# Blocks 12 to 15 of a routed expert layer in chunks of 3 and 1 in place of 2 and 2

## What was changed

Chunk 4 takes blocks 12 to 14 and chunk 5 block 15 alone. The tiles per chunk become 31, 31, 31, 31, 31 and 15 in place of 31, 31, 31, 31, 23 and 23, so 170 both times. Stages 10, 11 and 12 run 11, 12 and 18 tiles in place of 12, 14 and 19, and the tail 36 in place of 32. The table of chunk 4 is computed in the stage after block 14, which is stage 12, where it was stage 11 after block 13. On GpSimd the fill of chunk 4 comes after block 14's scatter, and block 9's gather, which stood there, moves behind the last fill. The fill of chunk 4 in stage 11 falls away by itself, since block 13 ends no chunk now.

```diff
-CHUNKS = ((0, 3), (3, 3), (6, 3), (9, 3), (12, 2), (14, 2))
+CHUNKS = ((0, 3), (3, 3), (6, 3), (9, 3), (12, 3), (15, 1))
...
-    3: ((10, 2, 13, 12), (11, 0, 13, 14), (12, 2, 6, 5)),
-    4: ((12, 7, 20, 14), (13, 0, 8, 9)),
-    5: ((13, 9, 31, 23),),
+    3: ((10, 2, 13, 11), (11, 0, 13, 12), (12, 2, 9, 8)),
+    4: ((12, 11, 20, 10), (13, 0, 20, 21)),
+    5: ((13, 21, 35, 15),),
...
             scatter(NBLK - 2, (0,))
             rstd_of(2 * NBLK)
             scatter(NBLK - 2, (1,))
-            gather(OWN)
+            fill(NCH - 2)
             scatter(NBLK - 1)
             fill(NCH - 1)
-            for blk in range(OWN + 1, NBLK):
+            for blk in range(OWN, NBLK):
                 gather(blk)
```

## The program it belongs to

```python
mod = (silu(c) @ wmod).reshape(32, 6, 1, 128)
sa, ca, ga, sb, cb, gb = (mod[:, i] for i in range(6))   # ga, gb kept away from zero
h = layernorm(x) * (1 + ca) + sa
x = x + ga * attn(h)        # a scan over the positions: position i attends to a window
                            # of the 64 values before it, which are outputs of the scan;
                            # then tanh(v) * h + h and a layer norm
h = layernorm(x) * (1 + cb) + sb
x = x + gb * ffn(h)

def ffn(h):                 # top 2 of 8 experts, gates by softmax
    logits = h @ router_w + router_b
    gates, idx = softmax(top_k(logits, 2))
    return sum(gate_e * (relu(h @ W1[e] + b1[e]) @ W2[e] + b2[e]) for the two e of each token)
```

## Where the time went without the edit

| | |
|---|---|
| time, median of 3 runs | 946.94 us (944.27 to 947.03) |
| the profiled execution: its time, its span | 945.58 us, 943.8 us |
| busy: PE, DVE, ACT, POOL | 682.6, 667.9, 399.5, 398.5 us |
| last scan stage (11) ends, by its last block of coefficients | 774.6 us |
| block 15's epilogue: attention statistics, hidden rows, slots | 782.8, 792.6, 807.9 us |
| statistics for the second rstd end; GpSimd begins that rstd | 790.80, 791.00 us |
| GpSimd between 797.6 and 816.3 us | idle, then eight gathers of block 9, then block 15's scatters |
| table of chunk 5, `over` to `first`, 16 operations | 808.00 to 812.00 us |
| the four parts of one tile on PE, in the steady part | 0.89 + 0.89 + 0.22 + 0.11 us |
| output stores, first issued to last issued | 912.86 to 937.99 us |
| PEclk: 800 to 840, 840 to 860, 860 to 900 us | 1.00, 0.83, 1.00 |

### Its profile

How to read it: one execution, slowest core, us unless ns; L and a number is a source line. 1 busy time by engine, 2 the same in 40 slices (tenths; PEclk the granted TensorE clock), 3 DMA queues, 4 the chain that set the end, 5 groups by cost and what they waited for, 6 DMA issues and landing times.

```text
span 943.8 us, 26145 instructions
## 1 busy us (share of the span) xinstructions
PE 682.6 (72%) x7916; PEld 606.9 (64%) x7916; DVE 667.9 (71%) x3275; ACT 399.5 (42%) x1412; POOL 398.5 (42%) x510
## 2 busy tenths in 40 slices
PE   2244224279797978887897988789698987999960
PEld 2233223268676866776786777677687877999950
DVE  5776659986978786888878688887858886314313
ACT  0371001236362644545362544436264554665640
POOL 6642265431221524633340544333253554375614
PEclk9556556569897987999697889879699898998985
DMA  5560001234251524444252435333353564677743
GB/s 162 152 177 1 4 28 38 63 87 122 53 148 22 149 79 122 126 113 126 53 157 69 133 103 142 96 105 111 89 154 100 152 178 124 176 204 192 220 122 88
DMA packets 116250, 107.09 MB, mean 113 GB/s; under 512 B 15921, under 2 KB 88561, under 8 KB 116114
## 3 DMA queue, kind: packets, MB, share of 16 engines
q1 hardware_dynamic: 99954, 81.94, 32.0%
q0 software_dynamic: 9920, 20.34, 7.4%
q10 hardware_dynamic: 6240, 3.15, 1.2%
HBM read 75.22 MB, written 27.26 MB: 109 GB/s over the span
## 4 chain that ended last, share of the span: by engine, by line
PE 50%; DVE 29%; POOL 6%; issue 6%; ACT 5%; DMA 2%; SPq 1%; ACTq 1%; POOLq 0%; DVEq 0%
PE ps_h L969 15%; PE ps_y L987 12%; PE ps_wide L922 6%; PE ps_wide L944 3%; PE ps_y L988 3%; PE ps_wide L937 3%; DVE prod L1447 2%; PE ps_scan L902 2%; PE ps_x L962 2%; DVE col L1454 2%; ACT hid L753 2%; DVE h_rows L1206 1%; DVE cross L1457 1%; DVE stats L1155 1%; ACT wgt L740 1%
## 5 line engine op out<-in xcount | busy, mean ns | idle before, releaser
L969 PE MATMUL ps_h<-x_T,w_cur 128*128 128x128 f32 x1360 | 203.5, 297 | 10.9 <-ACT hid L753 7.9
L969 PEld LDWEIGHTS ps_h<-x_T,w_cur 128*128 128x128 f32 x1360 | 180.9, 206 | 34.7 <-issue 25.4
L753 ACT ACTIVATE hid<-ps_h,b_sb 128x128 f32<-128x128 f32 x680 | 194.5, 374 | 10.6 <-issue 9.7
L987 PE MATMUL ps_y<-w_sb,hid 128*128 x1360 | 185.8, 280 | 13.2 <-ACT y_out L761 8.6
L987 PEld LDWEIGHTS ps_y<-w_sb,hid 128*128 128x128 f32 x1360 | 166.7, 193 | 22.4 <-issue 22.3
L595 POOL TENSOR_TENSOR rstd<-mv,eps_t 128x4 f32<-128x4 f32 x32 | 6.4, 201 | 352.0 <-DVE mv L1161 266.5
L608 POOL DMA_INDIRECT xs_dram<-h_rows,slots x128 | 126.8, 991 | 37.7 <-issue 37.4
L740 ACT ACTIVATE wgt<-cross 128x1 f32<-128x1 f32 (+3 forms) x192 | 60.8, 317 | 135.8 <-DVE cross L1459 82.2
L1445 DVE SCALAR_TENSOR_TENSOR prod<-wgt,cross 128x1 f32<-128x1 f32 (+3 forms) x192 | 33.0, 172 | 85.0 <-ACT wgt L740 78.6
L761 ACT ACTIVATE y_out<-ps_y 128x128 f32<-128x128 f32 x170 | 47.0, 276 | 107.0 <-PE ps_y L988 103.9
L631 POOL DMA_INDIRECT yc<-y_dram,y_slots x72 | 71.4, 992 | 42.9 <-DMA out_dram<-yc 22.2
(11 more groups left out here) (221 smaller groups left out, 1313.7 us busy)
## 6 DMA issues: line engine op xcount, KB each, us to landing
w_cur<-in_L_ffn_W_dram SPq DMA_DIRECT2D x170, 256.0 KB
xg<-xs_dram SPq DMA_DIRECT2D x170, 64.0 KB
y_dram<-y_out SPq DMA_DIRECT2D x170, 64.0 KB
x_sb<-in_L_attn_feature_dram SPq DMA_DIRECT2D x64, 64.0 KB
ring_rows<-v_rows SPq DMA_DIRECT2D x44, 64.0 KB
out_dram<-yc SPq DMA_DIRECT2D x36, 64.0 KB
w_sb<-in_L_ffn_W_dram SPq DMA_DIRECT2D x8, 256.0 KB, 4.1
xs_dram<-h_rows,slots POOLq DMA_INDIRECT x128
```

The costliest lines, as they stand in the source:

```text
L753: m = act.activation(hid[:, i % 2, f, :], ps_h[:, i % 2, 128 * f:128 * (f + 1)], ACT.Relu, bias=b1_sb[:, e, f:f + 1])
L969: m = pe.matmul(ps_h[:, i % 2, 128 * f:128 * (f + 1)], w1_cur[:, i % WRING, 128 * f:128 * (f + 1)], x_T[:, i % 2, :], start=True, stop=True)
L987: pe.matmul(ps_y[:, 0:128], hid[:, i % 2, f, :], w2_sb[:, e, f, :], start=(f == 0), stop=False)
```

## Forecast, written ahead of the run

The prediction took TensorE to be the limit near the end, followed by the last tile's store, gathers, combine and output stores. TensorE's +8.0 us less 6.9 us saved gave +1.1 us: 948.2 us, range 941.5 to 954.

## Measured

Slower: a run takes 1.6% more time than it did.

| | before | changed |
|---|---|---|
| time, median of 6 runs each | 946.34 us (943.72 to 951.02) | 961.23 us (960.25 to 965.38) |
| ratio, 95% interval | | 1.0165 [1.0133, 1.0197], 15.6 us |
| span of the profiled execution | 943.8 us | 959.5 us |
| busy PE, DVE, ACT, POOL | 682.6, 667.9, 399.5, 398.5 us | 689.0, 669.3, 401.6, 398.8 us |
| last scan stage ends | 774.6 us | 773.8 us |

TensorE ends 16.5 us later and the last gather is issued 15.6 us later, so the two traces alone leave open which of them made the 15.7 us of span.

A forecast was written before the change was run, and what follows sets the result against it.

The forecast's parts named there:

- The scan stages give 3.3 us back: Stages 10 and 11, 55.8 us each before, run three tiles fewer and lose chunk 4's table: 3.3 us gained for both.
- Chunk 4's table delays block 15's hidden rows by 3.6 us: In block 15's epilogue, sixteen small operations ahead of GpSimd's second rstd delay the hidden rows TensorE awaits, about 3.6 us.
- A break of about 4 us ahead of chunk 4, in exchange for the one ahead of chunk 5: Chunk 4 waits for eight scatters and eight fills, about 4 us; the 3.3 us break ahead of chunk 5 disappears.
- Three tiles behind the scan cost 6.6 us: The three tiles taken out of stages 10 and 11 run after the scan instead: +6.6 us.
- TensorE ends about 8 us later: End of the tile stream: -3.3 + 6.6 + 3.6 + 0.7, rounded up for longer full tiles, about 8 us later.
- Only block 15 is left to gather, 8 gathers instead of 16, 10 us less: After the last tile, only block 15's 8 gathers remain instead of 16, giving back 10 us at the end.
- 28 output stores cap the saving at 6.9 us: All 28 sync-queue output stores follow the last tile store, 18.2 us at 0.65 us each, before 25.1: saving cut to 6.9 us.

## Afterwards

### Why the prediction was wrong

The forecast was 948.2 us, about no change; the kernel went from 946.34 to 961.23 us, ratio 1.0165 [1.0133, 1.0197]. (The forecast's own sum, 946.94 + 1.1, gives 948.0 us.)

**Main cause.** After the change three of the last four blocks belong to chunk 4, and their gathers, like block 15's, start only when chunk 4's last tile is stored. GpSimd therefore issues 32 gathers in one row at the end, from 910.22 to 949.21 us, 1.25 us apart, where before only 16 were left, from 914.84 to 933.60 us. The last one is issued 15.6 us later, and from there to the end the span is unchanged (10.2 and 10.3 us). The row is what binds: with 16 of the 32 left out the time fell by 8.7 us, to 952.57 us; with products worth 5.3 us added on TensorE in the last six tiles it ended 24.7 us after the first gather instead of 18.4 us, and the 49.3 us from first gather to end stayed as they were; and with chunk 4's last tiles stored two ticks earlier the kernel took 956.37 us, 4.9 us less. Two things made the row's end so late: its length, and TensorE's late chunk 4, which set its start. TensorE's lateness is no small part: with only the three tiles moved behind the scan in the kernel before, and 16 gathers at its end as before, the kernel already took 8.2 us more.

Point by point:

- *The scan stages give 3.3 us back.* They gave 2.2 us (55.5 and 53.9 us in place of 55.8 twice). The sign was right, the size 1.1 us too large.
- *Chunk 4's table delays block 15's hidden rows by 3.6 us.* Right: counted from the end of stage 11 they came 3.6 us later (795.35 - 773.8 = 21.55 us, before 792.57 - 774.6 = 17.97 us). TensorE's wait for them grew from 1.9 to 4.7 us. That the size fits is partly luck: the table was counted as sixteen operations ahead of the statistics, for which the later table in the kernel before took 4.0 us; in the trace it is twenty, fifteen ahead of the last statistics, after which GpSimd's second rstd began 2.7 us later from the end of stage 11 than before, and five between the statistics and the hidden rows, which add the rest.
- *A break of about 4 us ahead of chunk 4, in exchange for the one ahead of chunk 5.* The break itself was 4.57 us; the one that it replaced, put at 3.3 us, was 2.88 us. The break hangs on the delay of the last point as well: from the late rstd (begun at 792.90 us) the chain goes over four scatters and eight fills, back to back, to the last fill at 808.78 us. What comes with the break was missed: a wait of 1.24 us for ScalarE, and one of 3.94 us for the fourth tile's weights, which stood behind four output stores in the sync engine's queue, with the granted clock at a mean of 0.85 of 2.4 GHz from 808.9 to 832.0 us, where the kernel before had 1.00. With those four stores issued ten ticks later that wait was 0.6 us and the kernel took 962.79 us, no less, so this wait alone is not the cost of the restart.
- *Three tiles behind the scan cost 6.6 us.* With this part alone in the kernel before, TensorE ended 8.7 us later after the last scan stage, and the kernel took 954.06 us, ratio 1.0087 [1.0056, 1.0118]. The term was about 2 us too small: of the 8.7 us, 7.2 are busy time of TensorE, against 6.4 for three tiles of 2.1 us, and 1.5 are idle. What put them there no run separates.
- *TensorE ends about 8 us later.* It ended 16.5 us later, 928.6 instead of 912.2 us, twice the forecast. Counted from the last scan stage it is 17.2 us: 10.7 us more of busy time (134.0 against 123.3 us), of which three tiles at 2.1 us make 6.4 and the lower clock the likely rest (no run shows it alone), and 6.5 us more of idle.
- *Only block 15 is left to gather, 8 gathers instead of 16, 10 us less.* This is the step that failed. The gathers of blocks 12 to 14 were taken to be over when TensorE ends. That rests on a chunk's last tile being in `y_dram` soon after TensorE has made it. It was made at 895.0 us, but the sync engine issues its store six ticks after the tile's own, in program order behind the loads of chunk 5, at 905.86 us, 10.9 us later, and the first gather began at 910.22 us. Twenty-four gathers of 1.25 us from there end at 940 us, 11 us behind the last tile's store. The same lag was to be seen before the change. TensorE made chunk 4's last tile at 860.8 us; its store was issued at 871.35 us, 10.5 us later, and the gathers began at 875.02 us. It cost nothing there, since those 16 gathers were over 20 us before the last ones could begin.
- *28 output stores cap the saving at 6.9 us.* Their rate was right: with the 16 gathers left out, the 28 stores went out in one row of 18.1 us, forecast 18.2. As a limit it was wrong. Leaving out eight of these stores as well did not make the kernel faster (952.88 against 952.57 us). With the 16 gathers left out, 20.9 us followed TensorE's end instead of 31.6, which is 10.7 us less: all that the shorter last block promised. Of these, 7.0 us are the shorter row of stores (18.1 instead of 25.1 us), and 3.7 us lie between the last store's issue and the end of the span (2.1 instead of 5.8 us); why that piece is shorter is not shown.

With 16 gathers fewer the kernel is still slower than before, by 6.5 us (ratio 1.0069 [1.0041, 1.0096]). In its trace, of an execution 2.5 us under its median, it is 4.6 us: TensorE's lateness of 15.3 us less that gain of 10.7 us.

Put together, the forecast missed by 13.0 us. TensorE's end was 8.5 us later than forecast, the row of gathers cost 8.7 us, and the saving that it hides is 3.8 us larger than forecast: 13.4 us by these figures, which come from different runs.

How the chain misleads here: in the changed kernel it passes from TensorE at 926 us to a gather at 926.45 us, which reads as if the tile stream set the end. The GpSimd timeline shows gathers without a gap since 910.22 us, so no tile was waited for there. The Trainium skill (Perfetto Trace Analysis, section DMA Instruction — SWDGE (GPSIMD)) says that the profiled end of such an instruction is the end of its descriptor generation, and not of the data's move. The trace agrees: the last gather's bar is 0.95 us long and begins at 949.21 us, and its data were there 2.49 us after that. So the row of bars is GpSimd's own issue work.

### What to carry to other kernels

When a reduction or gather for a group of blocks may start only after the group's last tile, count the group's serial issue work from the store of that tile, not from the matmul that makes it, and compare its end with that of everything it runs beside. A larger group ahead of a small last one moves work towards the end instead of hiding it. And where an engine's queue shows no gap, a link of the chain into its middle is no proof of a wait: look for the last real gap, here the 41 us ahead of the first gather.

### What was not expected of the hardware

- The tile stream's restart costs more than its gap: of the 23.1 us from 808.9 to 832.0 us, with the 4.57 us break at their start, TensorE was idle for 9.8 us, and the mean granted clock was 0.85.
- The sync engine is as loaded as TensorE in the steady part: its load of a tile, load of the weights and store came every 2.17 us (903.69, then 905.86 us), against 2.12 us for a tile on TensorE, and it issued the store of a tile 10.9 us after TensorE had made it. That would explain why the waits that were removed at the restart came back later in the stream; no run tests it.
